# Two half-layers around an HGRN: first weight load ahead of the second x pair, first two units tile by tile, flag read later, orders changed

**Trace summary.** The page is one execution under the profiler, slowest core; times in us unless marked ns, Lnnn a source line. Parts: engine busy times, 40 slices in busy tenths (PEclk is TensorE's granted clock), DMA queues, the critical chain, the costliest instruction groups (busy, mean ns, idle before and its releaser), DMA issues.

```text
span 105.5 us, 1997 instructions
## 1 busy us (share of the span) xinstructions
PE 99.6 (94%) x656; PEld 89.6 (85%) x656; DVE 81.1 (77%) x185; ACT 71.7 (68%) x131; POOL 55.1 (52%) x62
## 2 busy tenths in 40 slices
PE   6989899999999899999999999999999999999970
PEld 6969778777988699999999999888887888889970
DVE  0599799889999976989788998898766538446651
ACT  5099899999664974957777579842889799067000
POOL 3221986853439994054360925705072976945640
PEclk9999999999999999999999999999999999999999
DMA  2999950000000000000000000000000000000155
GB/s 76 270 353 380 370 237 12 0 6 0 3 3 6 0 0 0 6 0 0 0 0 6 0 0 3 0 6 0 3 0 0 6 0 0 0 6 0 49 172 182
DMA packets 3517, 5.69 MB, mean 54 GB/s; under 512 B 432, under 2 KB 2608, under 8 KB 3376
## 3 DMA queue, kind: packets, MB, share of 16 engines
q1 hardware_dynamic: 3504, 5.51, 15.2%
HBM read 4.46 MB, written 1.05 MB: 52 GB/s over the span
## 4 chain that ended last, share of the span: by engine, by line
PE 68%; ACT 9%; DVE 6%; DMA 5%; issue 4%; SPq 3%; POOL 2%; DVEq 0%; ACTq 0%
PE ring L1062 17%; PE pair_ps L1155 14%; PE ring L1100 12%; PE ring L1106 12%; PE pair_ps L1062 7%; DMA w_gu_raw<-w_gu_in 5%; PE xt_ps L1040 5%; ACT hp L507 2%; ACT silu_g L498 2%; ACT xn L475 2%; POOL rstd L354 1%; SPq L268 1%; PE xt_ps L1155 1%; DVE w_o L791 1%; ACT squares L457 1%
## 5 line engine op out<-in xcount | busy, mean ns | idle before, releaser
L361 POOL TENSOR_TENSOR hp<-h,hp 128x512 fp32r<-128x512 f32 x18 | 25.1, 1408 | 14.0 <-ACT hp L507 14.0
L1106 PE MATMUL ring<-xt_lo,w_gu 128*128 128x512 f32 x76 | 24.3, 401 | 0.0
L1100 PE MATMUL ring<-xt_hi,w_gu 128*128 128x512 f32 x76 | 23.8, 394 | 0.1
L1155 PEld LDWEIGHTS pair_ps<-w_dn,hp 128*128 128x128 f32 x165 | 21.0, 191 | 1.3 <-issue 0.8
L1155 PE MATMUL pair_ps<-w_dn,hp 128*128 128x256 f32 x165 | 21.9, 285 | 0.2 <-ACT hp L517 0.2
L749 DVE SCALAR_TENSOR_TENSOR h<-ring,scales,silu_g 128x512 f32<-128x512 f32 (+1 forms) x23 | 17.0, 748 | 5.9 <-ACT silu_g L498 3.9
L498 ACT ACTIVATE silu_g<-ring,scales 128x512 f32<-128x512 f32 (+1 forms) x23 | 15.7, 685 | 6.8 <-PE ring L1106 6.7
L354 POOL TENSOR_TENSOR rstd<-var_eps,neg_half 128x2 f32<-128x2 f32 x12 | 9.0, 750 | 16.8 <-DVE var_eps L702 16.6
L1100 PEld LDWEIGHTS ring<-xt_hi,w_gu 128*128 128x128 f32 x76 | 14.0, 188 | 3.4 <-issue 0.5
L1106 PEld LDWEIGHTS ring<-xt_lo,w_gu 128*128 128x128 f32 x76 | 13.2, 189 | 2.8 <-issue 0.7
L475 ACT ACTIVATE xn<-x,shift,rstd 128x256 f32<-128x256 f32 x20 | 10.9, 595 | 5.5 <-DVE shift L729 5.4
(11 more groups left out here) (86 smaller groups left out, 162.9 us busy)
## 6 DMA issues: line engine op xcount, KB each, us to landing
w_gu_raw<-w_gu_in SPq DMA_DIRECT2D x4, 256.0 KB, 4.1
w_at_raw<-w_attn_in SPq DMA_DIRECT2D x1, 1024.0 KB, 10.3
x<-x_in SPq DMA_DIRECT2D x3, 256.0 KB, 4.1
w_dn_raw<-w_down_in SPq DMA_DIRECT2D x1, 768.0 KB, 7.3
out<-x SPq DMA_DIRECT2D x3, 256.0 KB, 2.3
w_gu_raw<-w_gu_in SPq DMA_DIRECT2D x1, 384.0 KB, 5.5
x<-x_in SPq DMA_DIRECT2D x2, 128.0 KB, 2.1
out<-x SPq DMA_DIRECT2D x2, 128.0 KB, 2.2
```

Of the source, the lines that this page charges most:

```text
L361: pool.tensor_tensor(hp[:, FULL + c, cols], h32[:, n % SLOTS, :], hp[:, c, cols].bitcast(F32), ALU.subtract).then_inc(h_lo_by_pool, 1)
L1100: pe.matmul(row(bank((f, g, m))), w_gu[:, m, k, :], xt_hi[:, k, cols], start=(k == 0), stop=False)
L1106: last = pe.matmul(row(bank((f, g, m))), w_gu[:, m, k, :], xt_lo[:, k, cols], start=False, stop=(k == KD - 1))
L1155: last = pe.matmul(ps, hp[:, part, cols], w_dn[:, c, :], start=(part == 0), stop=(part == HPARTS - 1))
```

**Timings so far.**

| what | value |
|---|---|
| median of 3 runs (lowest, highest) | 107.57 us (106.81, 107.77) |
| the profiled execution's own time | 107.38 us |
| its span in the trace | 105.5 us |
| TensorE granted clock | 1.0 of full speed throughout |
| VectorE busy | 81.1 us (77%) |
| ScalarE busy | 71.7 us (68%) |
| GpSimd busy | 55.1 us (52%) |
| w_gu_raw pieces of 256 KB, from issue to landing | 4.1 us |

**Reference program.**

```python
def ffn(x):        # hidden 704; W = (wq.astype(float32) - 128) * scale[:, None], wq int32
    return qlinear(silu(qlinear(x, wq_gate, s_gate)) * qlinear(x, wq_up, s_up), wq_down, s_down)

def hgrn(x):
    i, f, g = x @ Wi.T, x @ Wf.T, x @ Wg.T
    gate = sigmoid(f)
    i_in = silu(i) * (1.0 - gate)
    o[t] = gate[t] * o[t-1] + i_in[t]      # associative scan over the tokens
    rms = rsqrt(mean(g * g) + 1e-5)
    return (g * rms * g_norm_weight * silu(o)) @ Wo.T

x = x + 0.5 * ffn(layernorm(x))
x = x + hgrn(layernorm(x))
x = x + 0.5 * ffn(layernorm(x))
```

**Patch.**

- Piece 0 of the gate and up weights is loaded ahead of the second pair of x.
- The high products of units 0 and 1 for the first pair are taken tile by tile, each tile when its own high part is there: 8 matmuls of 128 columns in place of 4 of 256.
- The second pair's low products of the first six units come ahead of the load of the flag, all but the last one of each unit, which stands behind it. The branch holds only the low parts of the weights; the second version of the first units (`first_units_again`) is gone.
- GpSimd reduces the first flag ahead of its cast of piece 3. ScalarE takes the squares of piece 0 ahead of its cast, and the cast of piece 2 goes from VectorE to ScalarE.
- VectorE makes low parts 10, 14, 15, 16, 18, 19 and 22 of h too (12 to 23 are those of the second feed-forward), GpSimd all of the attention's; two adds change places between the two engines.
- The attention's units run in the same order for every pair, and the lists of all engines are reordered throughout in small steps.

```diff
@@ -60,12 +60,12 @@
 INF_BITS = int(np.float32(np.inf).view(np.int32))
 RING = 4
 SLOTS = 4
-ADD_BY_DVE = ((0, 0), (0, 1), (0, 2), (1, 0))
-H_LO_BY_DVE = (2, 4, 5, 11, 17, 23)
-A_LO_BY_DVE = (3,)
+ADD_BY_DVE = ((0, 0), (0, 1), (0, 3), (1, 1))
+H_LO_BY_DVE = (2, 4, 5, 10, 11, 14, 15, 16, 17, 18, 19, 22, 23)
+A_LO_BY_DVE = ()
 AT_LO_BY_DVE = (0, 3)
 XN_BY_DVE = ((0, 0), (0, 1))
-ATTN_ORDER = ((0, 0), (0, 1), (0, 2), (1, 1), (1, 0), (1, 2), (2, 1), (2, 0), (2, 2), (3, 0), (3, 1), (3, 2))
+ATTN_ORDER = ((0, 0), (0, 1), (0, 2), (1, 0), (1, 1), (1, 2), (2, 0), (2, 1), (2, 2), (3, 0), (3, 1), (3, 2))
 WARMUP, REWARM = 11, 1
 PARTS = [(part, c) for c in range(HC) for part in ((c, FULL + c) if c < FULL else (HPARTS - 1,))]
 assert 2 * TAIL == P and sum(PIECES) == UNITS and SEQ == PT
@@ -269,8 +269,8 @@
 
             for t in range(2):
                 sp.dma_start(x[:, t, :], x_tiles[:, t, :]).then_inc(first_loaded[t], 16)
+            load_w(0)
             load_x(1)
-            load_w(0)
             load_w(1)
             load_w(2)
             sp.dma_start(scales[:, :], scales_in).then_inc(scales_loaded, 16)
@@ -386,55 +386,48 @@
 
             layer_rstd(0, 0)
             layer_rstd(0, 1)
+            check(0)
             cast(3)
-            check(0)
             layer_rstd(0, 2)
             cast(4)
             check(1)
             layer_rstd(0, 3)
             cast_down(1)
             h_lo(0, 0, 0)
+            h_lo(0, 0, 1)
             cast_down(0)
...
-            out_rms(1)
             sum_of_squares(2)
             layer_rstd(2, 1)
             gated_lo(2)
-            sum_of_squares(3)
             out_rms(2)
+            gated_lo(3)
             out_rms(3)
             layer_rstd(2, 2)
+            h_lo(1, 0, 0)
             layer_rstd(2, 3)
-            h_lo(1, 0, 0)
             h_lo(1, 0, 1)
...
@@ -566,12 +559,13 @@
                 act.copy(a_hi(p), state[:, p % 2]).then_inc(a_hi_ready, 1)
 
             act.wait_ge(consts_ready, 4)
+            check_squares(0)
             cast(0)
             xt_high_first(0)
             xt_high_first(1)
             cast(1)
-            check_squares(0)
             check_squares(1)
+            cast(2)
             check_squares(2)
             xt_high(0, 1)
             check_squares(3)
@@ -579,62 +573,62 @@
             normalise(0, 2)
             silu_gate(0, 0, 0)
             silu_gate(0, 0, 1)
-            check_squares(len(PIECES))
             silu_gate(0, 0, 2)
             h_high(0, 0, 0)
             normalise(0, 3)
             silu_gate(0, 0, 3)
             xt_high(0, 2)
+            h_high(0, 0, 1)
             xt_high(0, 3)
-            h_high(0, 0, 1)
             silu_gate(0, 0, 4)
             h_high(0, 0, 2)
             silu_gate(0, 0, 5)
             h_high(0, 0, 3)
             silu_gate(0, 1, 0)
+            h_high(0, 0, 4)
+            check_squares(len(PIECES))
             check_squares(len(PIECES) + 1)
-            h_high(0, 0, 4)
             h_high(0, 0, 5)
-            silu_gate(0, 1, 1)
             tail_copy(0, 0)
             attn_weights_high(0)
+            attn_weights_high(1)
+            silu_gate(0, 1, 1)
...
@@ -892,35 +886,34 @@
             xt_low_first(0)
             xt_low_first(1)
             normalise(0, 1)
-            cast(2)
             layer_stats(0, 2)
+            low(1)
             layer_variance(0, 2)
             xt_low(0, 1)
             layer_stats(0, 3)
             layer_shift(0, 2)
             layer_variance(0, 3)
+            low(2)
+            low(0)
+            h_product(0, 0, 0)
+            layer_shift(0, 3)
+            h_product(0, 0, 1)
             low(3)
-            low(0)
-            low(1)
-            h_product(0, 0, 0)
-            h_product(0, 0, 1)
-            layer_shift(0, 3)
             low(4)
-            low(2)
             h_product(0, 0, 2)
+            xt_low(0, 2)
             h_product(0, 0, 3)
-            xt_low(0, 2)
             xt_low(0, 3)
             h_product(0, 0, 4)
             h_lo(0, 0, 2)
             h_product(0, 0, 5)
             h_product(0, 1, 0)
+            h_lo(0, 0, 4)
+            scale_w_o()
             low_down(0)
-            h_lo(0, 0, 4)
             h_lo(0, 0, 5)
             low_down(1)
             attn_weights_low(0)
-            scale_w_o()
             h_product(0, 1, 1)
             ffn_evac(0, 0)
             add_ffn(0, 0)
...
+            h_lo(1, 0, 2)
             h_product(1, 0, 5)
+            h_lo(1, 0, 3)
             h_product(1, 1, 0)
             h_product(1, 1, 1)
+            h_lo(1, 0, 4)
+            h_lo(1, 0, 5)
             h_product(1, 1, 2)
-            h_lo(1, 0, 5)
+            h_lo(1, 1, 0)
             h_product(1, 1, 3)
+            h_lo(1, 1, 1)
             ffn_evac(1, 0)
             h_product(1, 1, 4)
             h_product(1, 1, 5)
+            h_lo(1, 1, 4)
             h_lo(1, 1, 5)
             ffn_evac(1, 1)
-            add_ffn(1, 0)
+            add_ffn(1, 1)
             ffn_evac(1, 2)
             last_evac(0)
             last_add(0)
@@ -1062,12 +1062,16 @@
                     last = pe.matmul(ps, w, v, start=(j == 0), stop=(j == len(parts) - 1))
                 return last
 
+            def early_step(part, p, m, k):
+
+                first = part is xt_hi and (p, k) == (0, 0)
+                return pe.matmul(bank((0, 0, m))[:, p, :], w_gu[:, m, k, :], part[:, k, pair_cols(p)], start=first,
+                                 stop=(part is xt_lo and (p, k) == (1, KD - 1)))
+
             def early(part, p, m):
 
                 for k in range(KD):
-                    last = pe.matmul(bank((0, 0, m))[:, p, :], w_gu[:, m, k, :], part[:, k, pair_cols(p)],
-                                     start=(part is xt_hi and k == 0), stop=(part is xt_lo and k == KD - 1))
-                return last
+                    early_step(part, p, m, k)
 
             def early_high(p, m):
 
@@ -1079,15 +1083,36 @@
                     pe.wait_ge(gu_cast[piece_at.index(m)], 1)
                 early(xt_hi, p, m)
 
+            def early_high_tile(t, m):
+
+                if m == 0:
+                    pe.wait_ge((first_hi, xt_hi_ready)[t], 1)
+                if t == 0 and m in piece_at:
+                    pe.wait_ge(gu_cast[piece_at.index(m)], 1)
+                cols = slice(t * P, (t + 1) * P)
+                for k in range(KD):
+                    pe.matmul(bank((0, 0, m))[:, 0, cols], w_gu[:, m, k, :], xt_hi[:, k, cols], start=((t, k) == (0, 0)),
+                              stop=False)
+
             def early_low(p, m):
 
                 if m == 0:
                     if p == 0:
                         pe.wait_ge(first_lo, 1)
                     pe.wait_ge(xt_lo_ready, p + 1)
-                last = early(xt_lo, p, m)
-                if p == 1:
-                    last.then_inc(unit_done, 1)
+                if p == 0:
+                    early(xt_lo, p, m)
+                else:
+                    early_step(xt_lo, p, m, 0)
+
+            def early_end(m):
+                early_step(xt_lo, 1, m, KD - 1).then_inc(unit_done, 1)
+
+            def rest_of_early(wide_weights):
+
+                with pe.If(wide_weights >= EXACT_BITS):
+                    for m in range(EARLY):
+                        weight_rest(0, 0, m)
 
             def gate_up_high(f, g, m):
 
@@ -1126,20 +1151,6 @@
             def gate_up(f, g, m, wide_weights):
                 gate_up_high(f, g, m)
                 gate_up_low(f, g, m, wide_weights)
-
-            def close_begun():
-
-                pe.wait_ge(xt_lo_ready, len(GROUPS[0]))
-                for m in range(EARLY):
-                    early(xt_lo, 1, m)
-
-            def first_units_again():
-
-                close_begun()
-                for m in range(AHEAD):
-                    gate_up_high(0, 0, m)
-                    weight_rest(0, 0, m)
-                    low_products(0, 0, m).then_inc(unit_done, 1)
 
             def h_lo_upto(f, g, c):
 
@@ -1241,39 +1252,43 @@
             transposes_first(0)
             transposes_first(1)
             keep_warm(REWARM)
-            early_high(0, 0)
-            early_high(0, 1)
+            early_high_tile(0, 0)
+            early_high_tile(1, 0)
+            early_high_tile(0, 1)
+            early_high_tile(1, 1)
             early_high(0, 2)
             early_high(0, 3)
             early_low(0, 0)
             early_low(0, 1)
             early_low(0, 2)
+            early_high(0, 4)
             transposes(0, 1)
-            early_high(0, 4)
             early_high(0, 5)
             early_low(0, 3)
             early_low(0, 4)
+            early_low(0, 5)
             early_high(1, 0)
             early_high(1, 1)
             early_high(1, 2)
-            early_low(0, 5)
             early_high(1, 3)
+            early_low(1, 0)
+            early_low(1, 1)
+            early_low(1, 2)
             early_high(1, 4)
+            early_low(1, 3)
             early_high(1, 5)
-
```

(163 more changed lines are left out.)

16 lines of the change are left out of this document (5 added, 11 removed).

**Outcome.** The kernel now needs 1.4% less time.

The changed kernel took 105.83 us in the median (105.35 to 106.34, 4 runs) against 107.53 us before (106.81 to 107.77). The ratio is 0.9857, with a 95% interval of 0.9817 to 0.9897: 1.43% or 1.54 us faster. The profiled execution took 105.35 us, with a span of 103.3 us (before: 107.38 us and 105.5 us), so the two traces differ by 2.0 us, a little more than the medians.

What follows compares the result with a forecast made beforehand. The prediction took TensorE as the bound, 99.6 us of matmuls in a 105.5 us span. Its sum was 107.57 - 1.13 + 0.5 = 106.94, about 107.0 us, between 106.1 and 108.0 us.

Steps and rivals of the forecast that it cites:

- 1.13 us of TensorE's waits taken away: Waits before 12.29 us (0.38 us), at 14.10 us (0.33 us) and at 34.78 us (0.42 us), together winnable.
- 0.5 us lost again: Loss counted against the 1.13 us: four added matmuls, a later cast of the next piece, ScalarE's extra cast of piece 2.
- Step that failed first: Between 40 and 102 us: matmuls follow each other with next to no gap, so no gain was counted there.
- Second step: Before the transposes at 34.78 us: TensorE's wait of 0.42 us counted as what can be won.
- Third step: In the head: 0.38 us before the second pair's low products and 0.33 us of a weight load to be won.
- The split: First two units taken by tile: four more matmuls, about 0.6 us, mostly inside TensorE's wait for the next piece's cast.
- six more low parts in the second feed-forward: Second feed-forward: VectorE takes six more at 683 ns (GpSimd 1408 ns), has room, and TensorE gains nothing.
- The strongest rival: First 35 us: VectorE and ScalarE fall behind, three waits double, 108.7 us; chance of slower by over 1% 0.14.

Runs made afterwards that it cites:

- before, scaling and two moves: Kernel before with w_o scaled earlier, GpSimd making low parts of attention weights 1 and 2 earlier, ScalarE casting these weights earlier; 106.97 us against 107.48 us, ratio 0.9967.

**Why the prediction was wrong.**

The prediction gave 107.0 us, 0.5 us less than before, as 1.13 us of TensorE's waits taken away and 0.5 us lost again. It was 1.54 us. The direction was right, and the size was off in three places.

**The main cause.** The gain comes from the reordered lists behind the head, not from the changes of the head (load order, products tile by tile, the flag read later). Measured by whole executions: the changed head alone gained 0.10 us (interval from 0.35 us less to 0.15 us more), the changed lists up to the attention with the old ones behind them 0.95 us, so that about 0.85 us (known to about 0.5 us either way) belong to the first feed-forward, and the changed lists from the attention on, alone, 0.74 us. The old head with all of the changed rest gained 1.21 us. The parts add up to 1.69 us against 1.54 us of the whole, within the intervals, which are 0.25 to 0.45 us either way.

**Step that failed first: the second half was counted as nothing.** The prediction said that between 40 and 102 us the matmuls follow each other with next to no gap, and gave that part no gain. The changed lists there gained 0.74 us by themselves. The busy time of the kernel before seems to bear the prediction out (columns: stretch, length, busy us and instructions of PE, PEld, DVE, ACT, POOL):

```profile
40.00:50.00 10.00, 10.00 (x85) 9.86 (x85) 8.35 (x23) 6.67 (x13) 3.39 (x5) 1.00 0.01 2
50.00:60.00 10.00, 9.96 (x83) 9.71 (x83) 8.65 (x25) 7.60 (x15) 4.56 (x5) 1.00 0.01 2
```

But the busy ends of pipelined matmuls are modelled and lap over each other: a row of 0.28 us is followed by the next start after 0.12 us, so a delay of 0.2 us at the head of a group still reads as busy. The starts tell it. In the kernel before:

```profile
45.47 1.92 PE L1155 MATMUL pair_ps<-w_dn,hp 128*128 128x256 f32 x14
47.36 0.35 PE L1062 MATMUL ring<-xt_hi,w_at_hi 128*128 128x256 f32 x1
...
52.51 1.30 POOL L373 TENSOR_TENSOR hp<-state,hp 128x512 fp32r<-128x512 f32 x1 [0.48 <-ACT hp L566]
...
54.06 0.47 PE L1062 MATMUL pair_ps<-w_at_hi,hp 128*128 128x256 f32 x2
```

14 products of 0.12 us from 45.47 us end at 47.15 us, and the next unit starts at 47.36 us, after its low part of x^T had come at 47.06 us. The output product at 54.06 us starts 0.25 us after GpSimd's low part, which it reads, had ended at 53.81 us. After the change the four products of the mean square stand in the first slot, and GpSimd has that low part done 0.64 us ahead of the output product:

```profile
49.10 1.28 POOL L373 TENSOR_TENSOR hp<-state,hp 128x512 fp32r<-128x512 f32 x1 [3.35 <-ACT hp L559]
...
51.02 0.40 PE L1062 MATMUL pair_ps<-w_at_hi,hp 128*128 128x256 f32 x2
```

The stretch from the first attention product to the second feed-forward holds the same 256 matmuls in both traces, so all of the 0.55 us by which it is shorter are starts that stand less far apart. Against 0.12 us a product (0.09 us for a transpose or a mean-square column) they add up to 1.44 us of delay before and 0.89 us after. Which of the moved list entries removes how much of it was not taken apart. PEld's column showed it in small: 9.86 and 9.71 us before, 10.00 and 10.00 us in the same stretches after. The Trainium skill says the same in "Perfetto Trace Analysis", section "Identifying the Most-Contended Engine": matmul busy time misleads since matmuls are pipelined, and the busy share of the weight loads, beside the arithmetic done, is the better measure. The trace agrees for the attention, where the share rose by 0.43 us in 20 us. It does not carry over to other shapes: from 80 to 90 us of the kernel before, PEld reads 8.07 of 10 us, though the 512-column products there start 0.23 us apart with next to no gap, as one weight load takes only 0.19 us.

**Second step: the wait before the transposes was sized by itself.** The prediction took the 0.42 us before the attention's first transposes as what could be won there. The stretch around it, from the first down product to the first attention product, shrank by 0.79 us (12.94 to 12.15 us). What set it was VectorE. Its two scalings of the output weights took 1405 and 339 ns, the first beside a low part on GpSimd, ahead of the product h, the evacuation and the layer norm that feed these transposes; the add of the second pair behind them took 1.39 us in place of 0.69 us, again beside GpSimd:

```profile
27.54 1.30 POOL L361 TENSOR_TENSOR hp<-h,hp 128x512 fp32r<-128x512 f32 x1 [2.85 <-ACT hp L507]
27.58 1.67 DVE L791 TENSOR_SCALAR w_o<-w_at_raw,scales 128x256 f32<-128x256 f32 x2
...
33.19 2.54 POOL L349 TENSOR_TENSOR w_at_lo<-w_at_raw,w_at_hi 128x512 fp32r<-128x512 f32 x2
...
34.89 1.39 DVE L815 TENSOR_TENSOR x<-x,delta 128x512 f32<-128x512 f32 x1
```

After the change VectorE runs both without company:

```profile
23.22 0.61 DVE L785 TENSOR_SCALAR w_o<-w_at_raw,scales 128x256 f32<-128x256 f32 x2
...
32.69 1.30 POOL L361 TENSOR_TENSOR hp<-h,hp 128x512 fp32r<-128x512 f32 x1
...
33.98 0.69 DVE L809 TENSOR_TENSOR x<-x,delta 128x512 f32<-128x512 f32 x1
```

GpSimd's low part ends at 33.99 us, one hundredth after the add starts. With only the scaling put back to its old place, the changed kernel has 1387 ns for one of the two, 1.25 us for the add, 13.02 us for the stretch, and 0.39 us left of the 1.54 us. Moving the scaling alone in the kernel before is not enough: the wait before the transposes went, the add grew to 1.68 us, TensorE waited 0.55 us for the low part of x^T instead, and the time was not below that of before (ratio 1.0024, 0.9994 to 1.0054). With two moves on GpSimd and ScalarE as well it gained 0.35 us, and two low parts met each other (1.67 us on GpSimd, 1.78 us on VectorE). Over all ten traces the stretch is short exactly where both are free at once (times in us):

| kernel | slower of the two scalings | add of the second pair | first down product to first attention product |
|---|---|---|---|
| before | 1.41 | 1.39 | 12.94 |
| changed head alone | 1.41 | 1.38 | 12.83 |
| changed from the attention on | 1.41 | 1.39 | 12.94 |
| changed, scaling put back | 1.39 | 1.25 | 13.02 |
| before, scaling moved | 0.35 | 1.68 | 12.94 |
| before, scaling and two moves | 0.35 | 1.38 | 12.78 |
| changed | 0.35 | 0.69 | 12.15 |
| changed up to the attention | 0.35 | 0.69 | 12.15 |
| changed, second pair of x loaded first | 0.35 | 0.69 | 12.17 |
| old head, changed rest | 0.35 | 0.69 | 11.79 |

No kernel frees the add alone, and the lists differ in more than these two places, so the table fits the reading and does not prove that nothing else counts. Which moves keep the add free was not taken apart.

**Third step: the head.** 0.71 us of the 1.13 us were two waits in the head (0.38 us before the second pair's low products, 0.33 us of a weight load), and the prediction allowed 0.5 us of loss over all three waits, mostly for the matmuls split by tile. The waits did go, the flag's reduction came 1.55 us earlier, and the first product of unit 6 started at 13.85 us, with the transposes of the third pair already behind it. The split cost what the prediction gave: the first products started 0.33 us earlier (6.56 us, 6.89 us before), but took 0.50 us longer up to the first low product (8.13 us, 7.96 us before). Yet the kernel with the changed head alone gained only 0.10 us: its trace has a new wait behind the second flag (0.3 us of products, 0.8 us of the weight load), and the stretch to the attention is 12.83 us with the 0.4 us before the transposes still there, since VectorE meets GpSimd there as before. So a loss was rightly expected, but nearly all of the 0.71 us went. The changed head alone may still have gained up to 0.35 us.

**What held.** VectorE has room for the six more low parts in the second feed-forward and TensorE gains little from them: 34.01 us before and 33.86 us after for the stretch to the end. The strongest rival, that ScalarE and VectorE fall behind in the first 35 us and every wait doubles, did not happen.

In the kernel before, GpSimd's operation had started first (27.54 and 27.58 us), and the scaling ended 0.15 us after it; the slow add ended 0.55 us after GpSimd's. These two distances return in all ten traces: each of the four slow scalings ended 0.15 us, and each of the six slow adds 0.55 us, behind the operation of GpSimd that had started first, while the slow scalings took 1.39 to 1.41 us and the slow adds 1.25 to 1.68 us. The Trainium skill, "SBUF — State Buffer", section "SBUF: two separate sides", says that VectorE and GpSimd share a port pair under an exclusive lock, and that an operation of VectorE in a two-port mode, or with two SBUF inputs against a GpSimd instruction that reads SBUF, waits for the whole instruction of GpSimd that has it. The traces agree with a block rather than a slow-down. GpSimd can lose too: in the kernel before, the add of VectorE started at 30.54 us, and the low part that GpSimd started at 30.64 us took 1.75 us, 1.30 us otherwise, and ended 1.16 us behind the add. An operation with one input in PSUM is not held up; in the kernel before, the low part of x^T keeps its 0.68 us in the middle of GpSimd's work:

```profile
35.69 4.33 POOL L361 TENSOR_TENSOR hp<-h,hp 128x512 fp32r<-128x512 f32 x3
36.20 0.68 DVE L736 TENSOR_TENSOR xt_lo<-xt_ps,xt_hi 128x512 fp32r<-128x512 f32 x1
```

**What to carry to other kernels.**

Where VectorE and GpSimd both feed the engine that sets the time, look for one form of operation with a minimum and a maximum far apart (339 and 1405 ns here) and see what GpSimd ran at the time; then look at the next such operation on the same path before you move the first, since moving one alone took away a wait of 0.42 us at 34.78 us and brought one of 0.55 us at 36.79 us. Read the bounding engine by the starts at the same product in both kernels, not by its busy share: 0.55 us lay in stretches that read 9.96 to 10.00 us busy of 10.00 us.

**What was not expected of the hardware.**

- An add of 128x512 on VectorE from SBUF took 0.69 us alone and 1.25, 1.38, 1.39 and 1.68 us beside a low part on GpSimd, and a low part of the same size 1.78 us against 0.69 us. Each of them ended 0.55 us behind the operation of GpSimd that it met, whenever it had started. Operations with an input in PSUM did not change: the low part of x^T took at most 0.69 us in all ten traces.
- The same the other way: low parts of h on GpSimd that started while VectorE was in such an add ended 1.15 to 1.16 us behind it, 1.74 to 1.79 us long and not 1.30 us.
- Moving a single line in VectorE's list cost about 1.15 us (0.7 to 1.6 us) of a 106 us kernel, though the two operations moved need only 0.61 us together.
- Behind a wait of 1.65 us for late weights at the start of one execution, TensorE's granted clock was 0.5 of full speed (1.2 of 2.4 GHz) from 9 to 15 us. That execution took 110.01 us, the other four of the same kernel 105.91 to 106.16 us.
